# Attention: a head's products with values and the units of the projection spread between the fills of the next head's scores

## What was changed

TensorE's program no longer follows the schedule item by item. For head `hh` it loops over the fills of head `hh + 1`; after each fill it runs an equal share of head `hh`'s matmuls with the values, and an equal share of the 16 matmuls of each projection unit that the head has. The first matmuls with the values wait only for the exponentials that their column pair needs. In the schedule that the other engines follow, a head's value product becomes two items (one for each pair of 128-row tiles), a piece stands between them, and projection units come last in a head. The pieces per head become 1, 1, 2, 2 for blocks 0 to 3, with one more in heads 5 and 10 of block 3 (before: 1, 2, 2, 2 until the 128 are done, which was in head 8 of block 3). The amount of work is the same.

```diff
--- before.py
+++ after.py
@@ -83,6 +83,10 @@
     return seq, k
 
 
+
+MANY = (0, 0, 0, 0, 1, 1, 1, 2, 1, 1, 2, 1, 1, 2, 1, 2)
+
+
 def att_schedule(k):
 
 
@@ -90,21 +94,21 @@
     seq = [("sc", 0)]
     slots = {0: [("onA", 0)], 1: [("onB", 0), ("onA", 1)], 2: [("ot", 0), ("onB", 1), ("onA", 2)],
              3: [("ot", 1), ("onB", 2), ("onA", 3)], 4: [("ot", 2), ("onB", 3)], 5: [("ot", 3)]}
-    many = (1, 1, 1, 2, 1, 1, 2, 1, 1, 2, 1, 2)
     for hh in range(4 * NH):
         qb, h = divmod(hh, NH)
         if hh + 1 < 4 * NH:
             seq.append(("sc", hh + 1))
         if qb > 0:
             seq += [(what, qb - 1, j) for what, j in slots.get(h, [])]
-            if h >= 4:
-                first = sum(many[:h - 4])
-                seq += [("wo", qb - 1, OORDER[qb - 1][n // 4], n % 4) for n in range(first, first + many[h - 4])]
-        for _ in range(2 if qb > 0 else 1):
+        seq.append(("pv", hh, 0))
+        for _ in range((1, 1, 2, 2)[qb] + (qb == 3 and h in (5, 10))):
             if k < 128:
                 seq.append(("piece", k))
                 k += 1
-        seq.append(("pv", hh))
+        seq.append(("pv", hh, 1))
+        if qb > 0:
+            first = sum(MANY[:h])
+            seq += [("wo", qb - 1, OORDER[qb - 1][n // 4], n % 4) for n in range(first, first + MANY[h])]
     seq += [("piece", i) for i in range(k, 128)]
     seq += [("onA", 3, 0), ("onA", 3, 1), ("onB", 3, 0), ("ot", 3, 0), ("onA", 3, 2), ("onB", 3, 1), ("ot", 3, 1),
             ("onA", 3, 3), ("onB", 3, 2), ("ot", 3, 2), ("onB", 3, 3), ("ot", 3, 3)]
@@ -478,7 +482,7 @@
         load_k(2)
         wo_n = 0
         for item in ATT:
-            if item[0] == "pv" and item[1] % 4 == 3 and item[1] // 4 + 3 < 16:
+            if item[0] == "pv" and item[2] == 1 and item[1] % 4 == 3 and item[1] // 4 + 3 < 16:
                 k = item[1] // 4
                 e.wait_ge(s["scm"].h, fills_before(4 * k + 4))
                 load_q(k + 3)
@@ -703,80 +707,101 @@
                 mm.then_inc(s["mm"].h, 1)
 
         e.wait_ge(s["c_neg"].h, 16)
-        wo_n = 0
-        for item in ATT:
-            if item[0] == "sc":
-                hh = item[1]
-                qb, h = divmod(hh, NH)
-                g, k = h // 4, hh // 4
-                if h == 0:
-
-                    if qb < 3:
-                        e.wait_ge(s[f"kT_in{qb}"].h, 16)
+
+        def scores(hh, fill):
+
+            qb, h = divmod(hh, NH)
+            g, k = h // 4, hh // 4
+            n = fills_before(hh) + fill
+            if fill == 0:
+                if h == 0 and qb < 3:
+
+                    e.wait_ge(s[f"kT_in{qb}"].h, 16)
                 e.wait_ge(s[f"qh_in{k % 3}"].h, (k // 3 + 1) * 16)
-                qT = at("qh", QH + (k % 3) * 4096 + (h % 4) * 1024, 512, BF16)
-                for fill in range(2 * qb + 2):
-                    n = fills_before(hh) + fill
-                    if n >= 2:
-                        e.wait_ge(s["ex"].h, n - 1)
-                    else:
-                        evicted(88 + 2 * n)
-                        evicted(89 + 2 * n)
-                    for half in range(2):
-                        c = fill * 2 + half
-                        cc = c - 4 * qb
-                        dst = (n % 2) * 2 + half
-                        if cc < 0:
-                            mm = e.matmul(bank(dst), kT(g, c), qT, start=True, stop=True)
+            qT = at("qh", QH + (k % 3) * 4096 + (h % 4) * 1024, 512, BF16)
+            if n >= 2:
+                e.wait_ge(s["ex"].h, n - 1)
+            else:
+                evicted(88 + 2 * n)
+                evicted(89 + 2 * n)
+            for half in range(2):
+                c = fill * 2 + half
+                cc = c - 4 * qb
+                dst = (n % 2) * 2 + half
+                if cc < 0:
+                    mm = e.matmul(bank(dst), kT(g, c), qT, start=True, stop=True)
+                else:
+                    e.matmul(bank(dst, cc * 128, 512 - cc * 128), kT(g, c), qT[:, cc * 128:512], start=True, stop=True)
+                    mm = e.matmul(bank(dst, cc * 128, 128), ident, neg, start=False, stop=True, skip_group_check=True)
+            mm.then_inc(s["scm"].h, 1)
+
+        def weighed(hh, a, b):
+
+            qb, h = divmod(hh, NH)
+            for j in range(4):
+                last = 4 * qb + j
+                first = 4 * qb * j + j * (j + 1) // 2
+                for c in range(last + 1):
+                    if not a <= first + c < b:
+                        continue
+                    if j % 2 == 0 and c == 0:
+
+                        e.wait_ge(s["ex"].h, fills_before(hh) + 2 * qb + 1 + j // 2)
+                        if hh == 0:
+                            evicted(92 + j // 2)
                         else:
-                            e.matmul(bank(dst, cc * 128, 512 - cc * 128), kT(g, c), qT[:, cc * 128:512],
-                                     start=True, stop=True)
-                            mm = e.matmul(bank(dst, cc * 128, 128), ident, neg, start=False, stop=True,
-                                          skip_group_check=True)
-                    mm.then_inc(s["scm"].h, 1)
-            elif item[0] == "pv":
-                hh = item[1]
-                qb, h = divmod(hh, NH)
-                g = h // 4
-                e.wait_ge(s["ex"].h, fills_before(hh + 1))
-                for jp in range(2):
-                    if hh == 0:
-                        evicted(92 + jp)
-                    if hh > 0:
-                        e.wait_ge(s["pve"].h, 2 * (hh - 1) + jp + 1)
-                    for j in (2 * jp, 2 * jp + 1):
-                        last = 4 * qb + j
-                        for c in range(last + 1):
-                            mm = e.matmul(bank(4 + jp, (j % 2) * 129, 129), prob(hh, c, j * 128, 128), v129(c, g),
-                                          start=(c == 0), stop=(c == last))
-                    mm.then_inc(s["pvm"].h, 1)
-            elif item[0] == "wo":
-                _, qb, o, j = item
-                k = OLOAD[qb, o]
-                if wo_n == 0:
+                            e.wait_ge(s["pve"].h, 2 * (hh - 1) + j // 2 + 1)
+                    mm = e.matmul(bank(4 + j // 2, (j % 2) * 129, 129), prob(hh, c, j * 128, 128), v129(c, h // 4),
+                                  start=(c == 0), stop=(c == last))
+                    if j % 2 == 1 and c == last:
+                        mm.then_inc(s["pvm"].h, 1)
+
+        def project(n, a, b):
+
+            qb, o, j = n // 16, OORDER[n // 16][n % 16 // 4], n % 4
+            k = OLOAD[qb, o]
+            if a == 0:
+                if n == 0:
                     evicted(94)
                     evicted(95)
-                if qb < 3:
-                    if wo_n > 1:
-                        e.wait_ge(s["woe"].h, wo_n - 1)
-                    dst = 6 + wo_n % 2
-                else:
-                    e.wait_ge(s["woe"].h, max(wo_n - 3, 48))
-                    e.wait_ge(s["ex"].h, fills_before(64))
-                    dst = wo_n % 4
+                if qb == 3:
+                    e.wait_ge(s["woe"].h, max(n - 3, 48))
+                elif n > 1:
+                    e.wait_ge(s["woe"].h, n - 1)
                 e.wait_ge(s[f"oT{j % 2}"].h, (2 * qb + j // 2 + 1) * 16)
                 e.wait_ge(s[f"wo_in{k % 2}"].h, (k // 2 + 1) * 32)
-                for f in range(NF):
-                    mm = e.matmul(bank(dst), at("qof", QOF + j * 4096 + f * 256, 128, BF16),
-                                  at("wo", WO + (k % 2) * 16384 + f * 1024, 512, BF16),
-                                  start=(f == 0), stop=(f == NF - 1))
-                mm.then_inc(s["wom"].h, 1)
-                wo_n += 1
-                if wo_n == 48:
-
-                    e.wait_ge(s["wsum"].h, 1)
-                    e.wait_ge(s["woe"].h, 48)
-                    e.matmul(bank(6, 0, 2), onesq, wtot[:, 0:2], start=True, stop=True).then_inc(s["wtm"].h, 1)
+            dst = 6 + n % 2 if qb < 3 else n % 4
+            for f in range(a, b):
+                mm = e.matmul(bank(dst), at("qof", QOF + j * 4096 + f * 256, 128, BF16),
+                              at("wo", WO + (k % 2) * 16384 + f * 1024, 512, BF16), start=(f == 0), stop=(f == NF - 1))
+                if f == NF - 1:
+                    mm.then_inc(s["wom"].h, 1)
+
+
+        for fill in range(2):
+            scores(0, fill)
+        wo_n = 0
+        for hh in range(4 * NH):
+            qb, h = divmod(hh, NH)
+            total = 16 * qb + 10
+            more = MANY[h] if qb > 0 else 0
+            parts = 2 * ((hh + 1) // NH) + 2 if hh + 1 < 4 * NH else 1
+            for i in range(parts):
+                if hh + 1 < 4 * NH:
+                    scores(hh + 1, i)
+                weighed(hh, total * i // parts, total * (i + 1) // parts)
+                for z in range(more):
+                    a, b = NF * more * i // parts - NF * z, NF * more * (i + 1) // parts - NF * z
```

(33 more changed lines are left out.)

## The computation

```python
def attention_fwd(x, wqkv, wo, norm_w):          # x: [8, 2048, 2048]; 16 heads, 4 KV heads, head size 128
    xqkv = quant_input(x) @ wqkv.T
    ...
    xq, xk = apply_rope(xq, xk)
    scores = jnp.einsum('bsgph,btgh->bgpst', xq, k) * scale
    scores = jnp.where(causal, scores, -jnp.inf)
    probs = jax.nn.softmax(scores, axis=-1)
    out = jnp.einsum('bgpst,btgh->bsgph', probs, v).reshape(b, s, N_HEADS * HEAD_DIM)
    out = out * jax.lax.rsqrt(jnp.mean(out * out, axis=-1, keepdims=True) + EPS) * norm_w
    return quant_input(out) @ wo.T

def ffn(x, w_gate, w_up, w_down, ln_weight):     # weights 8192 x 2048 and 2048 x 8192
    # bit_linear: activations to 8 bits by row, weights to -1, 0, 1 by the mean of their absolute values
    h = jax.nn.silu(bit_linear(x, w_gate)) * bit_linear(x, w_up)
    return bit_linear(rms_norm(h, ln_weight), w_down)

xn = layernorm(x)
out = x + attention_fwd(xn, ...) * silu(ffn(xn, ...))
```

## The kernel as it stood

| | before |
|---|---|
| time, median of 3 runs | 3972.99 us (3826.17 to 4262.96) |
| the profiled execution's own time | 3814.77 us |
| its span on the slowest core | 3813.2 us |
| spans of the 8 cores | 3795.0 to 3813.2 us |
| TensorE busy | 3371.8 us (88%) |
| VectorE busy | 2003.0 us (53%) |
| ScalarE busy | 1726.7 us (45%) |
| GpSimd busy | 519.9 us (14%) |

### One profiled run, no edit

The page is one execution under the profiler, slowest core; times in us unless marked ns, Lnnn a source line. Parts: engine busy times, 40 slices in busy tenths (PEclk is TensorE's granted clock), DMA queues, the critical chain, the costliest instruction groups (busy, mean ns, idle before and its releaser), DMA issues.

```text
span 3813.2 us, 55403 instructions; the slowest of 8 cores (3795.0 to 3813.2 us)
## 1 busy us (share of the span) xinstructions
PE 3371.8 (88%) x16900; PEld 1563.9 (41%) x16900; DVE 2003.0 (53%) x3087; ACT 1726.7 (45%) x2668; POOL 519.9 (14%) x293
## 2 busy tenths in 40 slices
PE   1899656778784899999999999999999999999999
PEld 0344333444442344444444444444444444444444
DVE  6578454544415766666667777777765211121211
ACT  3156254666742466776766666666653000000000
POOL 1000000000000123333332333333320000000000
PEclk8999858999997999999999999999999999999999
DMA  9569989887837666666666666666647545454451
GB/s 209 134 194 275 226 244 242 227 236 201 205 66 159 205 192 198 211 199 210 192 191 205 201 214 198 203 213 201 212 155 240 143 123 118 122 133 128 104 138 58
DMA packets 485348, 698.44 MB, mean 183 GB/s; under 512 B 265664, under 2 KB 376256, under 8 KB 463424
## 3 DMA queue, kind: packets, MB, share of 16 engines
q1 hardware_dynamic: 449328, 658.72, 58.8%
q0 software_dynamic: 35728, 36.18, 6.4%
HBM read 575.77 MB, written 94.37 MB: 176 GB/s over the span
## 4 chain that ended last, share of the span: by engine, by line
PE 43%; DVE 16%; DMA 14%; ACT 13%; issue 8%; SPq 4%; DVEq 0%; ACTq 0%; POOL 0%; POOLq 0%
PE bank L855 12%; PE quad L855 12%; DMA h<-arena 9%; DVE arena L1126 5%; PE quad L786 5%; PE bank L770 4%; ACT arena L1318 3%; ACT arena L1260 3%; PE quad L702 3%; ACT arena L1265 3%; PE bank L702 3%; PE bank L750 2%; DMA arena<-wg 2%; DVE arena L996 2%; ACT arena L1360 2%
## 5 line engine op out<-in xcount | busy, mean ns | idle before, releaser
L786 PE MATMUL quad<-arena 128*128 128x512 fp8e4 x5120 | 1154.0, 380 | 80.5 <-ACT arena L1356 62.6
L786 PEld LDWEIGHTS quad<-arena 128*128 128x128 bf16 (+1 forms) x5120 | 493.9, 98 | 713.9 <-issue 140.5
L653 POOL TENSOR_TENSOR arena<-arena 128x1024 fp8e4<-128x1024 fp8e4 x240 | 482.6, 2030 | 1067.1 <-DVE arena L996 583.6
L786 PE MATMUL bank<-arena 128*128 128x512 fp8e4 x2048 | 483.8, 379 | 1.0 <-DVE arena L1176 1.0
L1260 ACT ACTIVATE arena<-arena,wsc 128x1024 int16<-128x1024 f32 x384 | 419.9, 1140 | 79.3 <-DVE arena L996 34.1
L855 PE MATMUL quad<-arena 128*128 128x512 fp8e4 x2048 | 444.6, 379 | 0.0
L855 PE MATMUL bank<-arena 128*128 128x512 fp8e4 x2048 | 444.6, 379 | 0.0
L1230 DVE TENSOR_TENSOR arena<-arena 128x512 bf16<-128x512 bf16 x64 | 27.0, 423 | 691.9 <-ACT arena L1414 661.1
L1356 ACT ACTIVATE arena<-quad 128x512 f32<-128x512 f32 x384 | 225.5, 587 | 262.5 <-DVE bank L1201 195.2
L1360 ACT ACTIVATE arena<-quad,c_ag 128x512 bf16<-128x512 f32 x256 | 176.3, 689 | 280.9 <-PE quad L786 164.6
L786 PEld LDWEIGHTS bank<-arena 128*128 128x128 f16 x2048 | 200.2, 98 | 243.2 <-issue 2.0
(11 more groups left out here) (139 smaller groups left out, 3221.5 us busy)
## 6 DMA issues: line engine op xcount, KB each, us to landing
arena<-wd SPq DMA_DIRECT2D x256, 512.0 KB, 5.7
arena<-wg SPq DMA_DIRECT2D x64, 1024.0 KB, 7.1
arena<-wu SPq DMA_DIRECT2D x64, 1024.0 KB, 6.6
arena<-wg SPq DMA_DIRECT2D x128, 512.0 KB, 5.3
arena<-wu SPq DMA_DIRECT2D x128, 512.0 KB, 5.4
h<-arena SPq DMA_DIRECT2D x256, 128.0 KB, 5.8
arena<-h SPq DMA_DIRECT2D x16, 2048.0 KB, 8.5
arena<-woT POOLq DMA_DIRECT2D x20, 1024.0 KB, 23.8
```

The lines of the kernel that those rows point to most:

```text
L653: e.tensor_tensor(wb(nb, out, 2 * j, 1024), wb(nb, a, 2 * j, 1024), wb(nb, b, 2 * j, 1024), ALU.subtract, saturate=False).then_inc(s[sem]. ...
L786: mm = e.matmul(bank(dst), xa(p, a, f), wb(nb, b, f), start=(start and f == 0), stop=(f == 7), skip_group_check=not start)
```

## Measured

Faster: a run takes 0.69% less time than it did.

The changed kernel takes 0.9931 of the time before, with a 95% interval of 0.9914 to 0.9949: about 26 us less, where 62 were forecast. It took 3793.4 to 3801.3 us, the kernel before 3822.6 to 3827.9 us. Both kernels also ran in a second, slower state now and then (up to 4262.96 us before, 4228.76 us after), and such executions are left out of every ratio and range here. The profiled execution took 3793.44 us; 3,753 was forecast, with a range of 3,712 to 3,812.

The account below looks back on a forecast made before the run. It took TensorE's and ScalarE's waits on each other to bound attention, and the DMA engines block 1. Block 1's 53 us and block 2's 10 made about 62 less on 3,815 us: 3,753 us, range 3,712 to 3,812.

Parts of the forecast that it names:

- The waits for the exponentials can mostly go: Attention, 510 to 1120 us: TensorE's 134.5 us of waits for exponentials can mostly go, where nothing else binds.
- Where the blocks lie, and their bytes: Attention blocks 1 to 3: 43.6, 38.9 and 22.9 MB before, 26.8, 38.9 and 39.7 MB after moving 16.8 MB.
- the 56.5 us of ScalarE's waits for up-weight pieces: Block 1 of attention: cited with DMA engines busy 0.92 at 238 GB/s as evidence that they bound this block.
- Block 1 loses 53 us and comes to 130: Block 1 of attention: from 183 us to about 130, 53 less, with TensorE busy 131 us in it.
- Block 2 loses 10 us: Block 2 of attention: from 182 us to about 172, 10 less, with a bound at 163 us.
- Block 3 ends where it was: Block 3 of attention: loses its waits for exponentials but gets 16 more pieces, so stays near 175 us.
- Block 0 is left as it was: Block 0 of attention: stays at 125 us, with the DMA busy 0.85.
- The strongest way to the other side: Attention: late pieces delay exponentials; block 3 grows 40 us, block 1 gains only 20, block 2 loses 10; about 3,845 us.

## Review

### Why the prediction was wrong

The kernel became 0.7% faster (ratio 0.9931, 0.9914 to 0.9949): about 26 us, where 62 (1.6%) were forecast. The main cause of the gain is the move of 16 pieces out of block 1. Attention is told here from its first exponential to its last, as the median of the 8 cores. With the new piece counts alone and TensorE in its old order the kernel took 0.9967 of the time before (0.9948 to 0.9985) and attention fell from 694 to 681 us, block 1 by 33 us while block 3 grew by 18. With the spreading alone (all of the change but its piece counts) attention fell only to 691. With both it is 674 us.

- **The waits for the exponentials can mostly go.** They went, from 136.9 to 16.5 us over blocks 1 to 3. The step that failed is that nothing would come in their place. The spread products with values need their bank evicted right at the start of a head, not at its end, and in heads 2 to 5 of each of blocks 1 to 3 VectorE first does the normalization of the block before. 12 waits of 6.3 to 6.9 us, 79.4 us in all, took their place. Heads 0 to 5 of these blocks grew from 204 to 228 us. With the normalization put behind the first of a head's two evictions, 48 of the 79.4 us went, and the others stayed, at the second eviction; 35 us of waits for exponentials came back; these heads fell to 211 us and attention by 14 to 19. So the waits were worth less than they lasted, since ScalarE is the next limit there: in heads 2 to 5 of block 3 it was busy 45.4 of 50 us already in the kernel before. For the slowest core no gain of this edit over the changed kernel was measured (0.9925, 0.9910 to 0.9941, against the kernel before); on the four cores whose mean granted clock was 0.95 or more the ratio was 0.990.
- **Where the blocks lie, and their bytes.** The blocks were cut at 600, 783 and 965 us, from diagonal fills counted only from 500 us on; by the last exponentials they end at 532, 710, 907 and 1132. Window times rate then gives 42.4, 45.5 and 32.9 MB in blocks 1 to 3 (178 us x 238, 197 x 231, 225 x 146 GB/s), and after the move of 16.8 MB an estimate of 25.6, 45.5 and 49.7 MB (the changed kernel's own windows give 28.1, 42.1 and 45.4). At the 238 GB/s that the prediction used the estimated bytes take 107, 191 and 209 us. Also, the 56.5 us of ScalarE's waits for up-weight pieces that stood beside block 1 are of 510 to 1120 us, and 30.5 of them lie in block 1.
- **Block 1 loses 53 us and comes to 130.** It fell from 176 to 150. This is the largest mis-sized term. Its heads 6 to 15 fell by 33 us, to 86; with thin loads (each piece load issued in attention moving 64 KB in place of 1 MB) they reach 76. Its heads 0 to 5 rose by 7, from 57 to 64 us, by the waits above. On the slowest core TensorE is busy 113 of the 152 us and waits 38.2: 27.1 for evictions of the value product, 8.9 for a load of the projection's weights, 2.2 for an exponential.
- **Block 2 loses 10 us.** It stayed at 196 to 198. By the right borders the bound by its bytes is 191 us of 197, not 163 of 182, and 177 us by the 42.1 MB that the changed kernel moved in it. So there was less room than forecast, but the loads alone do not explain 196. Its heads 6 to 15 gained 6 us (128 to 122), and its heads 0 to 5 gave back 8 (68 to 76) by the waits for evictions.
- **Block 3 ends where it was.** It did (226 and 225 us), as the difference of two terms: the spreading alone makes it 206 us, and the 16 pieces that come to it give 19 back. The pieces cost through their arrival where this could be separated: in heads 6 to 15 of block 2 with thin loads and all the summing kept, 122 us became 98, with TensorE busy 94 of 99 us; with full loads the DMA engines are busy 0.95 of that time at 241 GB/s.
- **Block 0 is left as it was.** By the right borders it took 97 us. Every kernel with the spreading has it at 99 to 104 us with full loads, those with the old order at 96 and 97. Why was not tried.

The sum is 20 us of attention in both profiles of the changed kernel, 694 to 674 us: 26 less in block 1, 3 to 7 more in block 0, and up to about 2 us either way elsewhere. The strongest way to the other side, pieces that hold back the exponentials and grow block 3 by 40 us, came as 19 us and was covered by the spreading's 20. The way was in the main another: in block 3 of the changed kernel ScalarE, which does the exponentials, waits 7.1 us for pieces, and VectorE, which does the evictions, 37.3. That block 3 came out as forecast is in part luck, as neither term had been sized.

### What to carry to other kernels

When a producer's work is moved earlier between two others, list what each piece of it waits for at its new place. A buffer that was needed back at the end of a step is now needed at its start, and whatever the evicting engine has ahead of it in its queue, even work of another stage that was free before, comes onto the path. A wait is worth no more than the room to the next limit: when 48 us of such waits were removed, attention gained 14 to 19 us, because ScalarE had little idle time in those heads. And a producer with two buffers has two such waits: what moves behind the first eviction can still stand ahead of the second. Where a stream of loads keeps the DMA engines 0.9 busy, moving it between stages is a trade, of which only the difference counts; take the stage borders from an event with one count per stage before multiplying windows by rates.

### What the runs showed of the hardware

With thin loads TensorE was almost never idle in heads 6 to 15 of block 3, and the granted clock there was neither full nor half. Its windows on the slow and on the last stretch of one core:

```profile
990.00:1015.00 25.00, 24.64 (x184) 15.23 (x187) 7.24 (x13) 17.76 (x23) 0.00 (x0) 0.81 0.11 32
1050.00:1074.00 24.00, 23.59 (x202) 14.77 (x204) 8.74 (x13) 18.71 (x25) 0.00 (x0) 1.00 0.09 29
```

At 0.81 the 25 us took 184 matmuls, at 1.00 the 24 us took 202. Heads 8 and 11 of block 3 take 15.8 us each there, where the kernel with the spreading and the old pieces takes 13.1 us for each: a factor of 1.21, near 1 / 0.81 = 1.23. All 8 cores show it in block 3, for 109 to 140 us in all. Of heads 6 to 15 it covers 95 to 137 us; a fifth of the clock lost over them is 18 to 26 us (an estimate from these numbers). That accounts for the last 23 us of the expected fall (141 us against 118): work whose waits are removed may be granted less clock.

In the same execution cores 0 and 1 had it in block 1 too, for 90 us, and the other six did not. The same 70 us on core 0 and on core 2, in heads 6 to 15 of block 1:

```profile
600.00:670.00 70.00, 69.30 (x441) 38.75 (x448) 23.60 (x45) 33.80 (x55) 3.35 (x4) 0.81 0.68 101
600.00:670.00 70.00, 69.96 (x542) 41.05 (x540) 28.24 (x51) 41.45 (x64) 1.78 (x3) 1.00 0.70 116
```

TensorE is busy throughout on both, and core 0 does 441 matmuls where core 2 does 542 (0.81 of them). These ten heads took 91 us on cores 0 and 1 and 76 on the others. With the spreading and the old pieces two cores of one die had it as well, for 146 and 149 us; 25 us of one of them:

```profile
800.00:825.00 25.00, 25.00 (x190) 15.29 (x189) 10.30 (x16) 17.71 (x25) 0.00 (x0) 0.81 0.96 273
```

The page TensorE: Matmul & The Clock Gate of the Trainium skill, section Seeing it yourself, tells of a peak-current limiter that takes a whole die to 13/16 of the clock, 81.2%. The rows agree in the level, 0.81, but not in that the whole die has it: in block 3 with thin loads all cores of both dies do, in block 1 only cores 0 and 1 do, and with the old pieces two of the four cores of one die.

The second point is smaller: the 6.6 us waits cost clock besides. In heads 2 to 5 of block 3, with four of them, the granted clock was 0.75 in the changed kernel. It was 0.86 in the same heads before, and 0.88 with the normalization behind the first eviction, which has none of these waits in block 3. The changed kernel's window:

```profile
920.00:987.00 67.00, 40.00 (x326) 26.76 (x326) 41.71 (x75) 45.98 (x63) 0.00 (x0) 0.75 0.64 171
```
